# Layer norm of each group of four tiles inside the stages, and one first block for loads, box features and norm

## What was changed

`layer_norm` goes. A `Norm` object has one method for each step of the norm of one group of four tiles, and the stages call them between their own instructions: groups 0 to 2 are normed in the stage that finishes their rows, and group 3 in the next one, among its first instructions. The reciprocal root, until now Ln and Exp on ScalarE, is a power on GpSimd. Box loads, box features, the first norm and the first step of the nearness features are one block. The length mask's instructions are issued inside the attention's own block. Hardware loops over groups are unrolled, and `settle` goes.

```diff
-def layer_norm(k, state=None, ahead=None):
...
+class Norm:
+
+    def __init__(self, k, ctx, xc=None, sq=None):
+        sb = lambda n, shape: [k.sb(ctx, k.name(f"ln_{n}"), shape) for _ in range(2)]
+        self.k = k
+        self.xc, self.sq = xc or sb("xc", [P, TPG, D]), sq or sb("sq", [P, TPG, D])
+        self.sum, self.var, self.rstd = sb("sum", [P, TPG]), sb("var", [P, TPG]), sb("rstd", [P, TPG])
+
+    def centre(self, dve, g, n):
+        nc, sig, parity = self.k.nc, self.k.sig, n % 2
+        rows = self.k.x[:, g * TPG:(g + 1) * TPG, :]
+        dve.wait_ge(*sig("ln_normal").got(n - 1))
+        nc.vector.tensor_reduce(self.sum[parity][:], rows, AX.X, ALU.add).then_inc(sig("ln_summed").sem, 1)
+        dve.wait_ge(*sig("ln_summed").got(n + 1))
+        nc.vector.scalar_tensor_tensor(self.xc[parity][:], self.sum[parity][:].unsqueeze(2).to_broadcast([P, TPG, D]),
+                                       -1.0 / D, rows, ALU.mult, ALU.add).then_inc(sig("ln_centred").sem, 1)
+
+    def square(self, act, n):
+        nc, sig, parity = self.k.nc, self.k.sig, n % 2
+        act.wait_ge(*sig("ln_centred").got(n + 1))
+        act.wait_ge(*sig("ln_turned").got(n - 1))
+        nc.scalar.activation(self.sq[parity][:], self.xc[parity][:], ACT.Square).then_inc(sig("ln_squared").sem, 1)
+
+    def variance(self, dve, n):
+        nc, sig, parity = self.k.nc, self.k.sig, n % 2
+        dve.wait_ge(*sig("ln_squared").got(n + 1))
+        nc.vector.tensor_reduce(self.var[parity][:], self.sq[parity][:], AX.X, ALU.add).then_inc(
+            sig("ln_squares_summed").sem, 1)
+        dve.wait_ge(*sig("ln_squares_summed").got(n + 1))
+        nc.vector.tensor_scalar(self.var[parity][:], self.var[parity][:], 1.0 / D, LN_EPS, ALU.mult, ALU.add).then_inc(
+            sig("ln_varied").sem, 1)
+
+    def root(self, pool, n):
+        nc, sig, parity = self.k.nc, self.k.sig, n % 2
+        pool.wait_ge(*sig("ln_varied").got(n + 1))
+        nc.gpsimd.tensor_tensor(self.rstd[parity][:], self.var[parity][:], self.k.minus_half[:], ALU.pow).then_inc(
+            sig("ln_rooted").sem, 1)
+
+    def scale(self, dve, n):
+        nc, sig, parity = self.k.nc, self.k.sig, n % 2
+        dve.wait_ge(*sig("ln_rooted").got(n + 1))
+        nc.vector.tensor_tensor(self.sq[parity][:], self.xc[parity][:],
+                                self.rstd[parity][:].unsqueeze(2).to_broadcast([P, TPG, D]), ALU.mult).then_inc(
+                                    sig("ln_normal").sem, 1)
+
+    def turn(self, pe, n, tile_of):
+        nc, sig, parity = self.k.nc, self.k.sig, n % 2
+        pe.wait_ge(*sig("ln_normal").got(n + 1))
+        pe.wait_ge(*sig("ln_out").got(n))
+        for t in range(TPG):
+            last = nc.tensor.transpose(tile_of(t), self.sq[parity][:, t, :], self.k.ident[:])
+        last.then_inc(sig("ln_turned").sem, 1)
+
+    def keep(self, act, g, n, turned, state=None):
+        nc, sig = self.k.nc, self.k.sig
+        act.wait_ge(*sig("ln_turned").got(n + 1))
+        if state is None:
+            nc.scalar.copy(self.k.xnT[:, g * GRP:(g + 1) * GRP].rearrange("p (t i) -> p t i", t=TPG), turned).then_inc(
+                sig("ln_out").sem, 1)
+        else:
+            seqs = slice(g * BPG, (g + 1) * BPG)
+            rows = turned.rearrange("p t (b j) -> p (t b) j", j=S)
+            nc.scalar.copy(state[0:S, seqs, 0:S], rows[0:S])
+            nc.scalar.copy(state[S:P, seqs, 1:S + 1], rows[S:P]).then_inc(sig("ln_out").sem, 1)
...
-def settle(eng, *waits):
...
+def box_start(k, t, ps, norm, geo):
...
+                for g in range(NG):
+                    rows = slice(g * TPG, (g + 1) * TPG)
+                    load(sp, f"x{g}", k.x[:, rows, :], d["x"].rearrange("(t p) d -> p t d", p=P)[:, rows, :])
...
+                landed(dve, "x0")
+                norm.centre(dve, 0, 0)
+                geo.reduce(dve, 0)
+                geo.compare(dve, 1)
+                landed(dve, "x1")
+                norm.centre(dve, 1, 1)
+                norm.variance(dve, 0)
...
-            box_loads(k, t)
-            box_features(k, t, psF)
-        layer_norm(k, ahead=lambda sp: weight_loads(k, t, sp))
...
+                    if norm_step(i, 0) is not None:
+                        dve.wait_ge(*sig("x_added").got(i))
+                        norm.centre(dve, i // TPG - 1, norm_step(i, 0))
+                    if norm_step(i, 1) is not None:
+                        norm.variance(dve, norm_step(i, 1))
                     if is_unit(i + 2):
-                        reduce(i + 2)
+                        geo.reduce(dve, i + 2)
                     if is_unit(i + 3):
-                        compare(i + 3)
-
-                def first(i):
-                    if is_unit(i + 2):
-                        reduce(i + 2)
-                    if is_unit(i + 3):
-                        compare(i + 3)
-
-                first(-3)
-                first(-2)
+                        geo.compare(dve, i + 3)
+                    if norm_step(i, 1) is not None:
+                        norm.scale(dve, norm_step(i, 1))
...
-            def group(g, first=False):
+            for g in range(NG):
                 for w in range(W):
-                    unit(g, w, True, not (first and w == 0))
-
-            group(0, True)
-            with engine.Fori(1, NG) as g:
-                group(g)
+                    unit(g, w, True, g + w > 0)
             unit(NG, 0, False, True)
...
+                    if g and w == 0:
+                        norm.root(pool, g - 1)
                     if front:
-                        settle(pool, (sig("v_proj"), n))
                         pool.wait_ge(*sig("v_proj").got(n))
...
+                    if w == W - 1 and 0 < g < NG:
+                        if mix:
+                            dve.wait_ge(*sig("x_added").got(g))
+                        else:
+                            dve.wait_ge(*sig("o_read").got(g))
+                        norm.centre(dve, g - 1, g)
+
+                norm.centre(dve, NG - 1, 0)
                 dve.wait_ge(loaded.sem, loaded.count)
...
-def length_mask(k, keep, lens, lens_f, jpos):
...
                     for e in range(EXPERTS):
+                        if g == NG - 1 and e == 0:
+                            norm.kept(pe, 1)
                         hidden(g, e)
+                        if g == 0 and e == 1:
+                            norm.turn(pe, 0, turned_tile)
+                            norm.kept(pe, 1)
+                            routing.logits(pe, routing.psB)
                         if e:
                             outputs(g, e - 1)
+                        if g and e == 5:
+                            norm.turn(pe, g, turned_tile)
...
                 pe.wait_ge(loaded.sem, loaded.count)
-                routing.logits(pe, psY[:, 1, :])
                 group(0)
                 routing.biases(pe)
-                with pe.Fori(1, NG) as g:
+                for g in range(1, NG):
                     group(g)
...
+                        if g and e == 0:
+                            norm.centre(dve, g - 1, g)
+                        if g and e == 2:
+                            norm.variance(dve, g)
+                        if g and e == 3:
+                            norm.scale(dve, g)
+
+                norm.centre(dve, NG - 1, 0)
+                norm.variance(dve, 0)
+                norm.scale(dve, 0)
...
-        state = sb("state", [P, B, S + 1])
-        layer_norm(k, state)
...
+                norm.square(act, 0)
+                step(-2, 2, -1)
+                norm.keep(act, NG - 1, 0, tiles_of(psC[:, 0:GRP]), state)
...
```

More of the change, by code:

```diff
@@ L201, in box_loads @@
[L201 to L237, removed]
@@ L260, in box_features, with landed @@
         count = [0]
+        def landed(eng, *which):
+            for name in which:
+                eng.wait_ge(k.loaded[name].sem, k.loaded[name].count)
         with nc.Block() as block:
@@ new lines, in _ @@
+            @block.gpsimd
+            def _(pool):
+                for n in names[0::2]:
+                    pool.sem_inc(k.signals[n].sem, 1)
+                landed(pool, "near_weights", "eye2")
+                nc.gpsimd.tensor_tensor(t["spread"][:].rearrange("p c h i -> p (c h) i"),
+                                        t["wg_near"][:].unsqueeze(2).to_broadcast([P, 2 * H, S]),
+                                        k.eye2[:].unsqueeze(1).to_broadcast([P, 2 * H, S]), ALU.mult).then_inc(
+                                            sig("spread_ready").sem, 1)
+                pool.wait_ge(*sig("halves_set").got(1))
+                for n in range(NG):
+                    norm.root(pool, n)
+                pool.wait_ge(*sig("spread_ready").got(1))
@@ new lines, in _ @@
+            @block.tensor
+            def _(pe):
+                for n in names[1::2]:
+                    pe.sem_inc(k.signals[n].sem, 1)
+                landed(pe, "rows", "pick")
+                for n in range(8):
```

(125 more changed lines are left out.)

410 lines of the change are left out of this document (261 added, 149 removed).

## What the kernel has to compute

```python
def _layernorm(x, axis=-1, eps=1e-05):
    m = jnp.mean(x, axis=axis, keepdims=True)
    v = jnp.var(x, axis=axis, keepdims=True)
    return (x - m) / jnp.sqrt(v + eps)

# L0: box-relational attention, 16 heads of 64     | top-1 of 8 experts, hidden 512
# L1: masked attention, one head                   | top-1 of 8 experts, hidden 128
# L2: attention, 16 heads of 8, by valid length    | top-2 of 8 gated experts, hidden 192
# L3: two-way cross attention with a gate          | local transformer, 6 layers, 16 heads of 64
```

## The kernel as it stood

| what | us |
|---|---|
| median of 3 runs (2793.58 to 2794.2) | 2793.79 |
| profiled execution, own time | 2795.37 |
| its span | 2793.6 |
| PE busy | 2443.7 (87%) |
| VectorE (DVE) busy | 1840.1 (66%) |
| ScalarE (ACT) busy | 1698.0 (61%) |
| GpSimd (POOL) busy | 1040.5 (37%) |
| mean granted clock of TensorE | 0.94 of full |

### Profiler output for the unedited kernel

The page is one execution under the profiler, slowest core; times in us unless marked ns, Lnnn a source line. Parts: engine busy times, 40 slices in busy tenths (PEclk is TensorE's granted clock), DMA queues, the critical chain, the costliest instruction groups (busy, mean ns, idle before and its releaser), DMA issues.

```text
span 2793.6 us, 61396 instructions
## 1 busy us (share of the span) xinstructions
PE 2443.7 (87%) x25312; PEld 1675.3 (60%) x25408; DVE 1840.1 (66%) x2552; ACT 1698.0 (61%) x2105; POOL 1040.5 (37%) x609
## 2 busy tenths in 40 slices
PE   5999799966786997648999999999999999999986
PEld 3899577745564554425665666566656666666553
DVE  6888411144685334357788878887888788878872
ACT  4566433322333112337888888888888888888873
POOL 0000000000000000027676766676767666767650
PEclk9999799986897998759999999999999999999998
DMA  4000110002000000000001000100100010000000
GB/s 135 2 2 2 35 35 1 0 0 70 0 0 1 1 0 0 0 16 2 2 2 34 9 2 2 34 9 2 34 9 2 2 34 9 2 2 2 2 5 12
DMA packets 34494, 35.67 MB, mean 13 GB/s; under 512 B 8368, under 2 KB 29510, under 8 KB 33350
## 3 DMA queue, kind: packets, MB, share of 16 engines
q1 hardware_dynamic: 33092, 31.99, 3.8%
q10 hardware_dynamic: 1156, 0.14, 0.0%
HBM read 31.07 MB, written 1.05 MB: 11 GB/s over the span
## 4 chain that ended last, share of the span: by engine, by line
POOL 29%; issue 25%; PE 1%; POOLq 0%; ACT 0%; DVE 0%
POOL lt_rotated L1382 15%; POOL lt_scaled L1388 7%; POOL lt_p L1404 6%; POOL lt_xs L1396 1%; PE lt_psC L1305 1%; PE lt_psC L1313 0%; POOLq L1387 0%; PE lt_psC L1277 0%; ACT lt_gl L1452 0%; DVE lt_hT L1558 0%; POOLq L1381 0%; POOLq L1175 0%; PE lt_psD L1266 0%; PE lt_psC L1322 0%; DVE x_rows L1619 0%
## 5 line engine op out<-in xcount | busy, mean ns | idle before, releaser
L1388 POOL TENSOR_TENSOR lt_scaled<-lt_rotated,lt_norms 128x1024 f32<-128x1024 f32 x192 | 371.5, 1956 | 337.7 <-ACT lt_norms L1446 337.7
L1382 POOL TENSOR_TENSOR lt_rotated<-lt_straight,lt_crossed 128x1024 f32<-128x1024 f32 x192 | 451.2, 2370 | 34.5 <-DVE lt_crossed L1542 34.5
L705 POOL COPY na_kv_u<-ctxT_sb 128x512 f32 (+1 forms) x8 | 4.9, 614 | 884.7 <-SPq L696 840.4
L1404 POOL TENSOR_TENSOR lt_p<-lt_p,lt_rsum 128x1024 f32<-128x1024 f32 x96 | 182.7, 1903 | 112.0 <-DVE lt_rsum L1599 111.9
L1548 DVE TENSOR_REDUCE lt_norm_sums<-lt_squares 128x32 f32<-128x2048 f32 x96 | 218.3, 2274 | 0.0
L1847 DVE SCALAR_TENSOR_TENSOR x_rows<-psY,route_weights,x_rows 128x128 f32 (+1 forms) x256 | 72.1, 344 | 214.7 <-PE psY L1803 214.1
L1828 ACT ACTIVATE hT<-psH,w_l_b 128x512 f32<-128x512 f32 x160 | 109.8, 687 | 168.2 <-PE psH L1793 167.4
L1216 PE MATMUL lt_psA<-bank,lt_xs 128*128 128x512 f32 x384 | 195.6, 633 | 4.6 <-POOL lt_xs L1396 3.3
L1585 DVE TENSOR_REDUCE lt_rmax<-lt_psD 128x16 f32<-128x1024 f32 x96 | 117.6, 1225 | 107.2 <-PE lt_psD L621 107.2
L1232 PE MATMUL lt_psD<-bank,lt_xs 128*128 128x512 f32 x384 | 180.7, 593 | 2.6 <-DVE lt_p L1588 2.6
L1216 PE MATMUL lt_psB<-bank,lt_xs 128*128 128x512 f32 x384 | 181.6, 595 | 0.4 <-issue 0.4
(11 more groups left out here) (303 smaller groups left out, 5813.2 us busy)
## 6 DMA issues: line engine op xcount, KB each, us to landing
bank<-in_L_Wqkv SPq DMA_DIRECT2D x6, 1536.0 KB, 8.3
bank<-in_L_Wo SPq DMA_DIRECT2D x6, 512.0 KB, 10.1
bank<-in_L_ffn_w SPq DMA_DIRECT2D x1, 2048.0 KB
lt_w<-in_L_W SPq DMA_DIRECT2D x6, 341.0 KB
w_l_W<-in_L_ffn_W SPq DMA_DIRECT2D x3, 512.0 KB, 6.6
ctxT_sb<-in_ctxT SPq DMA_DIRECT2D x1, 1024.0 KB, 8.3
w_l_w<-in_L_ffn_W SPq DMA_DIRECT2D x2, 512.0 KB
out_x<-x_rows SPq DMA_DIRECT2D x4, 256.0 KB, 2.3
```

The lines of the kernel that those rows point to most:

```text
L1382: nc.gpsimd.tensor_tensor(rotated[:, which, :], straight[:, which, :], crossed[:, which, :], ALU.add).then_inc(sig("qk_rotated").sem, 1)
L1388: nc.gpsimd.tensor_tensor(v3(scaled[:, which, :], H), v3(rotated[:, which, :], H), cols(norms[:, which * H:(which + 1) * H]), ALU.mult).th ...
L1404: nc.gpsimd.tensor_tensor(v3(p[:], H), v3(p[:], H), cols(rsum[:]), ALU.mult).then_inc(sig("p_ready").sem, 1)
```

## Expected

Where the change acts, a barrier and not an engine was taken as the limit. Savings of 95 + 3 + 15 + 10 + 7 less 32 charged make 98 us, hence 2696 us, with 2655 to 2732 as the range.

## Timing with the edit

The kernel now needs 1.1% less time.

The changed kernel takes 2764.53 us (median of 4 runs, 2760.18 to 2765.7) against 2793.99 before: 0.9888 of the time, with an interval of 0.9873 to 0.9902, so 29.5 us faster. The forecast was 2696, with 2655 to 2732 as its range. The profiled execution has a span of 2758.4 us, 35.2 less than before, and a mean granted clock of 0.946.

What follows compares the result with a forecast made beforehand.

Steps and rivals of the forecast that it cites:

- An all-engine barrier for the norm of 16 tiles costs 17.1 us at each boundary, and 12 to 15 us of it go at each of seven: Between stages, only the last group's norm stays, about 6 us plus 1; seven boundaries together save about 95 us.
- 1 to 2 us for each of some 28 group norms, 32 us in all: Inside the stages, norm steps add TensorE transposes and lengthen the narrow and small-head attentions' chains; 32 us charged.
- The first block saves about 15 us: At the kernel's start, the norm fills gaps of the feature work and first nearness features are ready earlier; about 15 us.
- Shorter pauses return about 10 us of clock: Behind norm blocks, four matmuls take 3.71 us, later two take 1.02; shorter pauses should return about 10 us.
- The strongest way to the other side: Power on GpSimd or in-order waits delay all 28 groups by 5 us or more: 140 us, about 2800; slower given 0.03.
- Unrolling: In the loops over groups, unrolled loops without computed waits give perhaps 7 us.

## Review

### Why the prediction was wrong

The prediction was 2696 us and the kernel takes 2764.53. The direction was right, and so was the place of the gain: the barriers between stages. The charge for the steps inside the stages was several times too small, and two smaller gains, of the first block and of the clock, hardly came.

- *An all-engine barrier for the norm of 16 tiles costs 17.1 us at each boundary, and 12 to 15 us of it go at each of seven.* This held where the stage isn't a chain of short steps: the three expert parts and the local transformer became 16.2, 8.7, 12.1 and 18.3 us shorter, 55.3 in sum, where four times 12 to 15 is 48 to 60. These are net figures: the norm steps inside the expert parts and the clock are in them.
- *1 to 2 us for each of some 28 group norms, 32 us in all.* This is the step that failed. In the masked, small-head and two-way attentions about 54 us of norm and mask blocks went (three of 17.1 us, as the forecast read it at one boundary, and 3 for the mask by its estimate), and the stages together became 17.9 us longer, so 72 us came back for 12 group norms: 6 us each. By the forecast 20 to 29 us should have come back, 2 to 5 left at each of the three boundaries and 14 for the twelve norms. That is some 43 to 52 of the 68.5 us by which it missed. In the first attention, bounded by TensorE, each of the three group norms inside cost 1.6 us, and there the charge was right. A two-way group grew from 27.4 to 34.6 us, four small-head tiles from 24.5 to 31.4.
- The main cause of the measured outcome is the place of the steps in the in-order queues, shown for the masked and two-way attentions. The power on GpSimd stood ahead of a copy that TensorE needed, square and variance stood between the shift and the sums, and the copy of the normed rows stood ahead of that of the attention's output. With the same steps moved to other places in the queues of these three attentions the kernel took 2725.99 us, 38.5 less. The masked and two-way stages lost 28.8 us by it, of 46.3 that had come back in them, with VectorE as busy as before; with the steps left out there they lost 25.4. Moving the power alone behind the copy took 17.4 us from these two stages and 12.2 from the kernel. So what the steps cost in them was for the greater part order and not work. The steps were otherwise moved together, so what each place is worth isn't known.
- What remains with the steps moved is about 38 us: 17.5 in the masked and two-way attentions and 21 in the small-head one, where moving returned 5.0 us and leaving out 7.8, less than that stage differs by with the same code. The norm of the last group at the head of each stage, the transposes and copies, and VectorE's work in the small-head attention are candidates. It wasn't taken apart, and for the small-head attention the cause stays open.
- *The first block saves about 15 us.* It ended at 43.8 us, where the norm block before ended at 43.9; only the early nearness features were a gain, and the attention's first addition to the rows came 2.6 us sooner. VectorE is busy for 29.57 of the 43.8 us, where it was for 23.53 of 43.9 before; 3.4 us of the rise are one instruction slowed beside one of GpSimd. With TensorE's unneeded semaphore increments behind its first matmuls instead of ahead of them, the block ended 3.5 us sooner. Why the rest of the 15 us didn't come wasn't measured.
- *Shorter pauses return about 10 us of clock.* The granted clock rose from 0.94 to 0.98 in the first expert part, but fell from 0.69 to 0.65 in the two-way attention and from 0.84 to 0.80 in the small-head one; the mean went from 0.94 to 0.946. Nor did the matmuls behind the pause get faster where the forecast had read their price: four took 3.75 us instead of 3.71. In the kernel before, TensorE was at 0.50 already in the 10 us ahead of that norm block, so the block wasn't what had brought it there; in the changed kernel it came out of the same attention at 0.50 and stayed there until about 641 us, 18 us behind the first matmul. Filling the new pauses of the small-head attention with 12 extra transposes each raised that stage's clock from 0.80 to 0.87, and the kernel took 2761.07 us, 3.5 less with intervals that overlap.
- *The strongest way to the other side: the power and the in-order waits around it hold up each group by 5 us or more.* This named the right mechanism. Its size came true on average in the 12 group norms of the three attentions, at 6 us, and not in the others. The forecast priced it for all 28 or for none, and not for a case between, and that is the one that came. The power's own length is the smaller part of it: with every power done twice the kernel took 2781.95 us, 17.4 more.
- Unrolling was put at 7 us without a row to support it. No run takes it alone, so it stays open whether that came.

One caution on sizes: stages whose code is the same differ between these kernels. The small-head attention took 135.1 us in the changed kernel and 143.8 with only the narrow attentions edited, at clocks of 0.80 and 0.73; the first expert part took 246.7 to 250.9 us, the masked attention 57.1 and 57.9, the two-way one 141.3 to 144.2, and the local transformer 1560.8 to 1564.7. So the 10.3 and 18.5 us that moving returned in the masked and two-way attentions stand well clear of this, and the small-head figures don't.

### What to carry to other kernels

Work that is moved into a stage to fill idle time costs its place in each in-order queue before it costs its duration: for every step, ask what stands behind it in that queue, whether that could already run, and who waits for it. Put such a step where its input is long ready and the next instruction isn't, and expect little from it in a stage that is one chain of short dependent steps on several engines. A stage bound by one busy engine takes it cheaply: 1.6 us per norm in the first attention here, against 6 on average in the three others.

### What the runs showed of the hardware

**Semaphore increments at the start aren't free, and took twice as long on TensorE's queue as on GpSimd's.** 51 increments took GpSimd's queue from 0.7 to 4.6 us (0.08 each) and TensorE's from 0.8 to 8.5 (0.15 each), in the answers for these two lines of the changed kernel:

```profile
L331 POOLq EVENT_SEMAPHORE  x51: 17/17/17, 0.7 to 4.6; - x51
```

```profile
L345 PEldq EVENT_SEMAPHORE  x51: 51/51/51, 0.8 to 8.5; - x51
```

**VectorE and GpSimd slow each other, and which one loses goes by which started first.** In the first block of the changed kernel:

```profile
6.08 3.62 POOL L333 TENSOR_TENSOR l_spread<-bf_wg_near,eye_sb 128x2048 f32<-128x2048 f32 x1 [5.64 <-DMA bf_wg_near<-in_L_wg_near]
6.11 3.63 DVE L374 TENSOR_SCALAR l_half_inv<-l_half_inv 128x64 f32<-128x64 f32 x1
```

The VectorE instruction started 0.03 us behind the one on GpSimd and ended 0.04 us behind it. In the kernel with TensorE's sums first, the same VectorE instruction started at 6.04, ended before GpSimd's began at 6.25, and took 0.20:

```profile
6.04 0.20 DVE L381 TENSOR_SCALAR l_half_inv<-l_half_inv 128x64 f32<-128x64 f32 x1
8.47 1.68 DVE L210 TENSOR_TENSOR l_logs<-l_sum_i,l_near 128x256 f32<-128x256 f32 x1 [2.23 <-ACT l_near L298]
```

There the subtraction, 0.43 us long in the changed kernel, fell beside GpSimd's 3.62 us and took 1.68; it ended 0.28 us behind it. The other way round, the `kv_u` copy on GpSimd took 1.56 us in all five places of the changed kernel where two VectorE multiplications with both inputs in SBUF overlapped it, the first of them already running, and 0.61 to 0.62 in the other seven. In the kernel with the norm steps moved within the queues, the copy started 0.08 us ahead of such a scaling and kept its 0.61 us, and the scaling took 1.07 instead of 0.68. The Trainium skill, SBUF — State Buffer, "Who interferes with whom", says that VectorE and GpSimd share a pair of ports under an exclusive lock, held for a whole instruction, and that an instruction of VectorE with two SBUF inputs collides with a GpSimd one that reads SBUF. The copies, the scalings and the subtraction agree with that. The `tensor_scalar` has one SBUF input; the section lists it among the operations that can enter a mode that uses both ports, which would fit its 3.63 us, but the trace doesn't name the mode.

**The power on GpSimd is slow the first time.** On 128x4 elements it took 2.94 us the first time and 1.01 to 1.06 us in the 31 others of the changed kernel, 28 of them at 1.01.
